# First group and channel norm: batches loaded by chunks of 768 columns, statistics between the centrings

## The edit

Each slot has a semaphore for loads and one for stores per chunk, and a chunk of 768 columns is loaded as soon as that chunk of the slot has been stored. The statistics of the next batch are taken chunk by chunk, after each of the three centrings, and put together (`aggregate`) after the third. On TensorE the averages of the next batch's group means come after the third variance, and on ScalarE the third root comes ahead of the next batch's group norm.

```diff
--- before.py
+++ after.py
@@ -836,16 +836,16 @@
         ones, group = sb("ones", [P, P]), sb("group", [P, P])
         gamma, beta = sb("gamma", [P, NT]), sb("beta", [P, NT])
         eps = sb("eps", [P, 1])
-        chunks_in = sb("chunks_in", [P, 1])
+        chunks_in = sb("chunks_in", [P, NT])
         x = [[sb(f"x{j}_{k}", [P, L]) for k in range(NT)] for j in range(2)]
         sq = [sb(f"sq{r}", [P, LC]) for r in range(4)]
         rstd = [sb(f"rstd{r}", [P, LC]) for r in range(2)]
-        stats, mv = sb("stats", [P, 6, 6]), sb("mv", [P, NT, 2])
+        stats, mv = sb("stats", [P, NT, 6, 6]), sb("mv", [P, NT, 2])
         gmean, spread, scale, shift = (sb(n, [P, NT]) for n in ("gmean", "spread", "scale", "shift"))
         psum_mu = [ctx.enter_context(nc.psum_tensor(f"{name}_mu{r}", [P, 2, 512], fp32)) for r in range(2)]
         psum_var = [ctx.enter_context(nc.psum_tensor(f"{name}_var{r}", [P, 2, 512], fp32)) for r in range(2)]
         s_w, s_eps = sem("constants_loaded"), sem("eps_set")
-        s_ld, s_st = [sem(f"x{j}_loaded") for j in range(2)], [sem(f"x{j}_stored") for j in range(2)]
+        s_ld, s_st = ([[sem(f"x{j}_{c}_{t}") for c in range(CH)] for j in range(2)] for t in ("loaded", "stored"))
         s_bn, s_stat, s_small = sem("bn_chunks"), sem("tile_stats"), sem("group_terms")
         s_bn2, s_lv = sem("spread_terms"), sem("log_variance")
         s_avg, s_rs, s_app = sem("group_averages"), sem("group_rstd"), sem("group_normed")
@@ -869,31 +869,35 @@
             for a, b in ((ones[:], d["ones"]), (group[:], d["group"]), (gamma[:], d["gamma"]), (beta[:], d["beta"])):
                 sp.dma_start(a, b).then_inc(s_w, 16)
 
-            def load(n, j, uses, fresh=False):
-                if not fresh:
-                    sp.wait_ge(s_st[j], uses * (16 * NT * CH))
+            def load(n, j, c):
+
                 for k in range(NT):
-                    sp.dma_start(x[j][k][:], src[bass.ds(n * NT + k, 1), :, :].rearrange("a p t -> (a p) t")).then_inc(s_ld[j], 16)
-
-            def store(n, j):
+                    sp.dma_start(cut(x[j][k], c), src[bass.ds(n * NT + k, 1), :, c * LC:(c + 1) * LC].rearrange("a p t -> (a p) t")
+                                 ).then_inc(s_ld[j][c], 16)
+
+            def store(n, j, c):
+                for k in range(NT):
+                    sp.wait_ge(s_af, n * 24 + (c * NT + k + 1 + CREDIT))
+                    sp.dma_start(dst[bass.ds(n * NT + k, 1), :, c * LC:(c + 1) * LC].rearrange("a p t -> (a p) t"),
+                                 cut(x[j][k], c)).then_inc(s_st[j][c], 16)
+
+            for j in range(2):
                 for c in range(CH):
-                    for k in range(NT):
-                        sp.wait_ge(s_af, n * 24 + (c * NT + k + 1 + CREDIT))
-                        sp.dma_start(dst[bass.ds(n * NT + k, 1), :, c * LC:(c + 1) * LC].rearrange("a p t -> (a p) t"),
-                                     cut(x[j][k], c)).then_inc(s_st[j], 16)
-
-            load(0, 0, 0, True)
-            load(1, 1, 0, True)
+                    load(j, j, c)
 
             def body(i, last):
                 for j in range(2):
-                    store(i * 2 + j, j)
-                    if not last:
-                        load(i * 2 + j + 2, j, i + 1)
+                    for c in range(CH):
+                        store(i * 2 + j, j, c)
+                        if not last:
+
+                            sp.wait_ge(s_st[j][c], i * (16 * NT) + 16 * NT)
+                            load(i * 2 + j + 2, j, c)
 
             pair_bodies(sp, body)
             for j in range(2):
-                sp.wait_ge(s_st[j], TG * 16 * NT * CH)
+                for c in range(CH):
+                    sp.wait_ge(s_st[j][c], TG * 16 * NT)
 
         @block.tensor
         def _(pe):
@@ -958,10 +962,9 @@
                     mean(n, 2)
                     variance(n, 1)
                     more = not (last and j == 1)
+                    variance(n, 2)
                     if more:
                         average_means(n + 1)
-                    variance(n, 2)
-                    if more:
                         average_spreads(n + 1)
 
             pair_bodies(pe, body)
@@ -972,18 +975,23 @@
                 dve.sem_inc(s, CREDIT)
             dve.memset(eps[:], EPS).then_inc(s_eps, 1)
 
-            def statistics(n, j, uses):
+            def statistics(n, j, c, uses):
+
+                dve.wait_ge(s_ld[j][c], uses * (16 * NT) + 16 * NT)
+                if c == 0:
+                    dve.wait_ge(s_stat, n * NT + CREDIT)
                 for k in range(NT):
-                    if k == 0:
-                        dve.wait_ge(s_avg, n * 2 + CREDIT)
-                        dve.wait_ge(s_ld[j], uses * (16 * NT) + 16 * NT)
-                    dve.wait_ge(s_stat, n * NT + (k + CREDIT))
-                    for q in range(6):
-                        ins = dve.bn_stats(stats[:, q, :], x[j][k][:, q * HB:(q + 1) * HB])
-                    ins.then_inc(s_bn, 1)
-                    dve.wait_ge(s_bn, n * NT + (k + 1 + CREDIT))
-                    dve.tensor_copy(chunks_in[:], stats[:, 5, 0:1])
-                    dve.bn_aggr(mv[:, k, :], stats[:, :, :].rearrange("p a b -> p (a b)")).then_inc(s_stat, 1)
+                    for q in (2 * c, 2 * c + 1):
+                        ins = dve.bn_stats(stats[:, k, q, :], x[j][k][:, q * HB:(q + 1) * HB])
+                ins.then_inc(s_bn, 1)
+
+            def aggregate(n):
+
+                dve.wait_ge(s_avg, n * 2 + CREDIT)
+                dve.wait_ge(s_bn, n * CH + (CH + CREDIT))
+                for k in range(NT):
+                    dve.tensor_copy(chunks_in[:, k:k + 1], stats[:, k, 5, 0:1])
+                    dve.bn_aggr(mv[:, k, :], stats[:, k, :, :].rearrange("p a b -> p (a b)")).then_inc(s_stat, 1)
 
             def group_terms(n):
                 dve.wait_ge(s_avg, n * 2 + (1 + CREDIT))
@@ -1008,19 +1016,21 @@
                     xc = halves(cut(x[j][k], c))
                     dve.tensor_tensor(xc, xc, banks(psum_mu[c % 2]), ALU.subtract).then_inc(s_xc, 1)
 
-            statistics(0, 0, 0)
+            for c in range(CH):
+                statistics(0, 0, c, 0)
+            aggregate(0)
             group_terms(0)
 
             def body(i, last):
                 for j in range(2):
                     n = i * 2 + j
                     more = not (last and j == 1)
-                    centre(n, j, 0)
-                    centre(n, j, 1)
+                    for c in range(CH):
+                        centre(n, j, c)
+                        if more:
+                            statistics(n + 1, 1 - j, c, i + j)
                     if more:
-                        statistics(n + 1, 1 - j, i + j)
-                    centre(n, j, 2)
-                    if more:
+                        aggregate(n + 1)
                         group_terms(n + 1)
 
             pair_bodies(dve, body)
@@ -1077,9 +1087,9 @@
                     root(n, 1)
                     square(n, j, 2)
                     affine(n, j, 1)
+                    root(n, 2)
                     if not (last and j == 1):
                         apply(n + 1, 1 - j)
-                    root(n, 2)
                     affine(n, j, 2)
 
             pair_bodies(act, body)
```

## The program it belongs to

```python
def _gn(v, G=32, eps=1e-5):                       # group norm, 32 channels x 48 x 48 to a group
    g = v.reshape(B_, G, C_ // G, H_, W_)
    m = jnp.mean(g, axis=(2, 3, 4), keepdims=True)
    s = jnp.var(g, axis=(2, 3, 4), keepdims=True)
    return ((g - m) / jnp.sqrt(s + eps)).reshape(v.shape)
...
xf = x.reshape(B, C, L).transpose(0, 2, 1)        # x is _gn(x): 8 batches, C = 1024, L = 2304
xn = _ln(xf, ln_gamma, ln_beta)                   # layer norm over the 1024 channels
...                                               # a selective scan, a second _ln, a projection,
x = x + _L0_conv_ref(_gn(x), ...)                 # then a second layer on the sum
```

## The kernel as it stood

| what | us |
|---|---|
| median of three runs | 20534.88 (20533.51 to 20536.85) |
| the profiled execution's own time | 20536.47 |
| its span | 20534.7 |
| first `normalise` to the next stage's first VectorE instruction | 0 to 942.63 |
| from one batch's group norm to the next one's on ScalarE | 371.61 to 483.81 |

### Its profile

How to read it: one execution, slowest core, us unless ns; L and a number is a source line. 1 busy time by engine, 2 the same in 40 slices (tenths; PEclk the granted TensorE clock), 3 DMA queues, 4 the chain that set the end, 5 groups by cost and what they waited for, 6 DMA issues and landing times. The chain is left out here.

```text
span 20534.7 us, 236079 instructions
## 1 busy us (share of the span) xinstructions
PE 15245.0 (74%) x59692; PEld 5843.0 (28%) x59692; DVE 17614.5 (86%) x14540; ACT 11476.0 (56%) x16181; POOL 15969.0 (78%) x5612
## 2 busy tenths in 40 slices
PE   5566666676666666666666777766766799989999
PEld 3311111111111111111111111111111355556666
DVE  4399999999999999999999999999999422258888
ACT  6656666666666666666666666666666211135555
POOL 3399999999999999999999999999999433324444
PEclk8766666666666666666666666666666899999999
DMA  3377777777777777777777777777777433322323
GB/s 161 145 179 173 179 177 175 179 178 174 179 174 179 177 175 180 177 175 178 174 179 177 174 180 177 175 178 174 179 178 175 122 112 112 111 84 110 115 109 111
DMA packets 1440396, 3295.82 MB, mean 161 GB/s; under 512 B 295153, under 2 KB 518148, under 8 KB 1403908
## 3 DMA queue, kind: packets, MB, share of 16 engines
q1 hardware_dynamic: 1438980, 3279.77, 61.4%
HBM read 2555.89 MB, written 700.71 MB: 159 GB/s over the span
## 5 line engine op out<-in xcount | busy, mean ns | idle before, releaser
L662 POOL TENSOR_TENSOR dbu<-du,bb 128x1536 f32<-128x1536 f32 x3072 | 10535.6, 3442 | 1023.4 <-DVE h L766 1003.5
L766 DVE TENSOR_TENSOR_SCAN h<-psum_da,dbu 128x768 f32<-128x768 f32 (+1 forms) x6144 | 10484.5, 1743 | 194.0 <-ACT psum_da L572 166.9
L572 ACT ACTIVATE psum_da<-delta,a_neg 128x768 f32<-128x768 f32 x6144 | 5519.0, 903 | 5071.2 <-DVE h L766 5019.6
L773 DVE TENSOR_TENSOR h<-h,psum_c 128x1536 f32<-128x1536 f32 x2304 | 3982.6, 1729 | 1.0 <-PE psum_c L409 1.0
L426 PE MATMUL psum_y<-h,fold 128*32 128x384 f32 x24576 | 3648.8, 704 | 1.3 <-DVE h L773 1.1
L409 PE MATMUL psum_c<-parts,pick 96*128 96x384 bf16 x2304 | 990.4, 430 | 3379.2 <-DVE h L773 3377.6
L670 POOL TENSOR_TENSOR h<-h,cb 128x1536 f32<-128x1536 f32 x768 | 2439.1, 3176 | 0.0
L1231 PE MATMUL proj_psum<-proj_y,proj_w 128*128 128x384 f32 x6144 | 1990.8, 486 | 17.2 <-ACT proj_y L1307 17.2
L409 PEld LDWEIGHTS psum_c<-parts,pick 96*128 96x128 bf16 x2304 | 232.5, 101 | 5671.6 <-DVE h L773 5589.3
L1274 DVE SCALAR_TENSOR_TENSOR proj_xin<-proj_psum,proj_bias,proj_xin 128x768 f32<-128x768 f32 x192 | 195.4, 1018 | 1523.7 <-PE proj_psum L1231 1523.7
L417 PE MATMUL psum_y<-u,diag_d 128*128 128x384 f32 x1536 | 1099.2, 869 | 531.7 <-DVE z L781 531.7
(11 more groups left out here) (240 smaller groups left out, 20316.2 us busy)
## 6 DMA issues: line engine op xcount, KB each, us to landing
delta<-delta_spill SPq DMA_DIRECT2D x1536, 384.0 KB, 7.0
du<-delta_spill SPq DMA_DIRECT2D x1536, 384.0 KB, 12.5
bb<-bc_spill SPq DMA_DIRECT2D x6144, 96.0 KB, 2.5
delta_spill<-delta SPq DMA_DIRECT2D x384, 384.0 KB, 2.8
delta_spill<-du SPq DMA_DIRECT2D x384, 384.0 KB, 3.3
cb<-bc_spill SPq DMA_DIRECT2D x1536, 96.0 KB, 2.5
xs<-normed_input SPq DMA_DIRECT2D x640, 192.0 KB, 3.3
norm_x<-in_x SPq DMA_DIRECT2D x64, 1152.0 KB, 14.0
```

The lines of the kernel that those rows point to most:

```text
L572: act.activation(psum_da[k % DA_RING][:, 1:LC + 1], delta4[k // DS % 2][:, b, :], ACT.Exp, scale=a_neg[:, g * DB + b:g * DB + b + 1]).then ...
L662: pool.tensor_tensor(dbu[k // 2 % DBU_RING][:, :, 1:LC + 1], du4[k // DS % 2][:, b:b + 2, :], spread(bb[g][:], 2, LC), ALU.mult).then_inc( ...
L766: dve.tensor_tensor_scan(hk[:, t:LC + 1], psum_da[k % DA_RING][:, t:LC + 1], dbu[k // 2 % DBU_RING][:, k % 2, t:LC + 1], 0.0, ALU.mult, AL ...
L773: dve.tensor_tensor(h[:, g * DB:(g + 1) * DB, t:t + HB], h[:, g * DB:(g + 1) * DB, t + 1:t + 1 + HB], spread(psum_c[:, 0:HB], DB, HB), ALU ...
```

## Measured

Run time went down by 0.69%.

The changed kernel takes 20389.22 us (median of six runs, 20387.33 to 20393.15) against 20535.65 us before (20531.66 to 20537.84): ratio 0.9931, interval 0.992 to 0.9941, 146.4 us less. It was forecast at 20,398 us, between 20,380 and 20,424.

A forecast was written before the change was run, and what follows sets the result against it. ScalarE was taken to carry the first norm's chain. Two waits gone (128 us) plus an earlier start (14), less reappearing waits (5), gain about 137 us: 20,398 us, range 20,380 to 20,424.

The forecast's parts named there:

- Both waits go, 128 us together: ScalarE, first norm: squares' wait for centring (78.3 us) and gamma and beta's for GpSimd (57.2 x 7/8) vanish, 128 us.
- The first batch starts 14 us earlier: First norm's start: first statistics begin with the first chunk and mostly overlap the loading, an estimated 14 us gained.
- Some 5 us of waits reappear, on the mean and on TensorE: First norm: some 5 us lost to waits on the mean and on TensorE, whose means run straight into the variances.
- the third centring comes free: VectorE: two of three statistics chunks find data long in place; third centring waits only for its mean; 78.3 us before.
- The rival with slower pieces: VectorE: smaller loads land late, statistics chunks hold up centrings, 5 us more per batch, 20,570 us; chance of slower 0.02.

## Looking back

### Why the prediction was right, and where the cause that it named was too narrow

**The main cause.** The change took two separate waits off ScalarE, which carries the first norm from batch to batch, and brought its batches from 112.20 to 92.31 us apart.

- *The statistics of the next batch no longer wait for a whole slot that is asked for late.* Before, they stood still for 27.77 us until eight whole tiles had landed, and kept the third centring, and with it ScalarE's third squares, waiting 12.31 us. Now they wait for one chunk of 768 columns at a time, and each chunk is asked for as soon as its place is free. With early loads and spread statistics both undone, but the waits kept by chunk, the kernel took 20388.86 us, no more than the changed one's 20389.22; with one edit on top, a wait for all three chunks ahead of the statistics, 20445.34 us: 56.5 us for that wait alone, 52.6 of it in the norm.
- *The third reciprocal root now comes ahead of the next batch's group norm*, so that GpSimd multiplies while ScalarE does 17.70 us of other work. This order put back alone cost 47.9 us (20437.08), 44.8 of it in the norm; made alone in the kernel before it gained 50.5 us in the norm, and GpSimd's hold on gamma and beta fell from 57.2 to 7.1 us.

**Both waits go, 128 us together: right.** They fell by 75.6 and 50.1 us, 125.7 in all.

**The first batch starts 14 us earlier: right,** 15.5 us (its scale starts at 40.83 us, before at 56.32). Its statistics start on the first chunk at 13.84 us, before at 27.67.

**Some 5 us of waits reappear, on the mean and on TensorE: 3 us short.** The squares wait 5.7 us more for TensorE, as foreseen; the group norm waits 2.5 us more for VectorE's shift, which was not. Together 8.2 us.

**What the sum left out** gave 7.5 us back, 5.4 in gamma and beta and 2.1 in the squares: eight gamma-and-beta passes in a row end after 7.44 us, while eight that each wait for GpSimd are each busy for their whole length; four squares in a row take 3.03 us, where the four that followed the centring took 3.43. This, and 5.9 us in the later stages, which is no more than runs of one kernel differ, outweighed what the terms above fell short, and the result came out 9 us below the forecast.

**Why the third centring comes free: rightly seen, but more was named as needed than is.** The prediction blamed a load that may start only when the last chunk of the older batch is stored, and had two of three statistics chunks "find their data long in place" after the change. They do find it in place: in the changed kernel only the first statistics wait for data. But the early loads are not needed for that. With the slot loaded only when all of it had been stored, the kernel took 20390.87 us, though the statistics then waited 10.98 us for their first chunk, and with the spreading undone as well it took 20388.86. The spreading over the centrings buys nothing either: with the loads early and the statistics whole between the second and the third centring it took 20394.12 us, with the norm ending at 801.33 us for 801.13. So with late loads it is the wait by chunk that frees the third centring.

Whether early loads would free it without the wait by chunk was not run. An estimate from rows says that they would. In the kernel with early loads and whole statistics, the eight transfers that bring the next batch's third chunk are issued from 350.9 to 355.1 us and land at most 6.8 us later, so by 361.9 us. The statistics start at 359.57 us there; a wait for all three chunks would hold them up 2.3 us and move the third centring from 381.65 to some 384 us, still ahead of the squares that need it at 390.99. Either part is then enough by itself, and the total could not tell the prediction's reason from the other: that the size came out right does not show that its reason was the one at work.

The Trainium skill, "DMA: Bandwidth & Descriptors", in its rules for kernel authors, advises to issue a transfer early and to wait on its semaphore late. The runs here agree with the second half: with late loads, a wait for each chunk ahead of its own statistics instead of one for all three was worth 56.5 us. Of the first half they show that it was worth nothing measurable once the waits were by chunk (20389.22 us with early loads, 20390.87 with late ones).

**What remains of the norm's 141.5 us.** The root's order (50.5 us, made alone in the kernel before), the wait by chunk (52.6, the end of the norm with and without the wait for all three chunks, 853.08 and 800.45 us) and the first batch (15.5) leave 22.9 us. The likeliest source was not run by itself: the statistics of a batch are now put together behind the third centring instead of ahead of it. Two of the kernels show what that is worth. Both have the root moved and wait for a whole slot that is loaded late; one is the kernel before with the root moved, the other the changed kernel with loads, spreading and waits undone, and it still loads in three pieces. The squares wait 73.8 us for centrings in the first and 51.2 in the second, 22.6 us less. One batch of the first, VectorE:

```profile
415.28 2.86 DVE L982 BATCH_NORM_STATS2 norm_stats<-norm_x 128x6 f32<-128x384 f32 x6 [15.72 <-DMA norm_x<-in_x]
...
441.62 6.94 DVE L1009 TENSOR_TENSOR norm_x<-norm_x,norm_mu 128x768 f32<-128x768 f32 x8
```

The third centring follows the start of the statistics after 441.62 - 415.28 = 26.34 us; in the second kernel it does after 22.10 us (415.05 - 392.95), with a wait for data that is no shorter (16.37 us). Over the six batches that wait, 6 x 4.2 = 25 us.

**The rival with slower pieces** (loads by chunk land late and hold up every centring, 20,570 us) did not come about. With early loads only the first statistics wait, 12.6 us in all. Even when the loads were made late and each chunk of statistics stood between two centrings, as that rival needs, the squares' 13.3 us more of waiting for centrings were made up by 16.3 us less for TensorE.

**A faster TensorE was not the cause.** Its granted clock, a mean over one batch between its levels of 1.2 and 2.4 GHz, rose from 0.80 to 0.89 of the upper one, but the squares waited longer for it than before, 108.7 us for 103.0.

### What to carry to other kernels

Before moving a load earlier, look at what its consumer waits for: a wait on a whole buffer can be cut into waits on pieces, in the order in which they are used, and if the pieces land faster than they are consumed, that alone may hide the load. Where an engine must hand a chunk to a slower one and take it back, look for long work of its own that can stand between the two. And take two waits apart by undoing one at a time, then all of the supposed causes together: parts that each cost nothing to undo may stand in for one another, or not matter at all.

### What the runs showed of the hardware

ScalarE's instructions in a row overlap. Eight gamma-and-beta passes of 1013 ns take 7.44 us together, (8 x 1.013 - 7.44) / 7 = 0.095 us less at each seam, and a pass that waits for its input loses that too. The Trainium skill, "ScalarE: Activation LUTs", in the section on what ACT_TABLE_LOAD costs, gives an overlap of about 93 ns for back-to-back activations; the trace agrees.

A small VectorE operation on two tiles in SBUF waits for GpSimd's multiply to end. The shift of 8 columns took 0.52 us in the batch at 322 us where it had taken 0.17 before. Timelines of the kernel after, VectorE and then GpSimd:

```profile
322.22 0.52 DVE L1010 SCALAR_TENSOR_TENSOR norm_shift<-norm_gmean,norm_scale 128x8 f32<-128x8 f32 x1 [9.11 <-ACT norm_scale L1050]
```

```profile
319.16 14.20 POOL L1108 TENSOR_TENSOR norm_x<-norm_x,norm_rstd 128x768 f32<-128x768 f32 x8 [6.48 <-ACT norm_rstd L1070]
```

The shift ended at 322.22 + 0.52 = 322.74 us, and GpSimd's second multiply at 319.16 + 2 x 14.20 / 8 = 322.71. Since the root moved, GpSimd is at work then in seven of the eight batches, and the group norm of these waits 0.59 us for the shift instead of 0.23: the 2.5 us above. The Trainium skill, "SBUF — State Buffer", in the section on SBUF's two separate sides, says that a VectorE operation with two SBUF inputs and a GpSimd one that reads SBUF take turns on a port pair, each for its whole instruction. The trace agrees for the VectorE operation; it does not show GpSimd waiting.
